# The seam between attention and the second feed-forward layer, and the last block of a macaron layer, reordered

## The chip, the cores and the metric

The kernel runs on one core of a Trainium2 chip. The metric is the device time of one execution in microseconds (us). TensorE (PE) multiplies, VectorE (DVE), ScalarE (ACT) and GpSimd (POOL) do the elementwise work, SyncE (SP) issues the DMAs.

## The reference

A macaron block over 2 sequences of 1024 tokens with 256 features, all in float32: half a feed-forward layer, attention, half a feed-forward layer.

```python
x = x + 0.5 * ffn(layernorm(x), W1, W2, W3)
x = x + attn(layernorm(x), Wqkv, bqkv, Wo, bo)
x = x + 0.5 * ffn(layernorm(x), W1, W2, W3)

def ffn(x, W1, W2, W3):            # hidden size 1024
    hidden = silu(x @ W1.T) * (x @ W3.T)
    return fwht(hidden) @ W2.T     # Walsh-Hadamard transform over the hidden axis

def attn(x, ...):                  # 16 heads of 16
    scores = k @ q.T / 4
    scores = triu(scores) - 10000 * tril(ones, k=-1)
    return (softmax(scores) @ v) @ Wo + bo
```

The Hadamard transform is folded into W2 once, at the start of the kernel.

## The kernel before

**Tiling.** The 2048 tokens are four blocks (chunks) of CH = 512 tokens, c = 0 to 3; the hidden axis is eight parts of 128, hc = 0 to 7. Every product is made from operands cut into a high and a low part, in three passes (high x high, high x low, low x high).

**A feed-forward layer** (feed_forward on every engine) goes through the 4 x 8 = 32 pairs of block and hidden part, numbered k. up (L500 to 512) makes twelve products of 512 columns: six of w1 into ps_gate, six of w3 into ps_lin, each with its part's bank hc % 2. ScalarE takes silu of the gate into u (L891). VectorE multiplies u by ps_lin (product, L1175). ScalarE copies u to its high part uh (hidden_hi, L897). VectorE subtracts for the low part ul (hidden_lo, L1180). Then down (L514 to 527) makes twelve products of 256 columns into ps_down, a step later than up: TensorE's order is up(k + 1), down(k). After the last hidden part VectorE adds ps_down to the tokens x (add_residual, L1142 to 1147), and SyncE stores the block (L452 to 455), 512 KB a block. Beside the hidden parts of one block stands what the next block needs (following, L849 to 857): transposes of its attention output (att_transposes, L478), the output projection, and the transposes of its normalised tokens (norm_transposes, L470), which VectorE and ScalarE then cut into xt.

**Attention** goes in eight units (2 sequences x 4 groups of 4 heads) of NSTEP = 12 steps each. A step s is a pair of query block and key tile; it has scores (L711, two pairs of heads, into the two halves of a PSUM pair), exponentials on ScalarE (L1032), on diagonal tiles a mask on GpSimd (L1509), and values (L724, into ps_o, one step later). In the last unit the loop of body (L798 to 836) runs over t = 0 to 8, with steps s = 3 to 11. Steps 4 to 8 have 512 columns, 9, 10 and 11 have 384, 256 and 128; steps 8 to 11 are diagonal. When ps_o is full, ScalarE copies it to o_raw (copy_o, L1042), TensorE transposes it into a ring bank (an "ot" item, L708), VectorE reads the bank (dsum and num, L1343 to 1348), and GpSimd scales it (L1529).

**The seam.** All orders are written out by hand, in one program per engine with semaphores between them. The last unit's spare places take the second layer's preparation for block 0: the token transposes at t = AT_SLOT, the output projection at t = WO_SLOT, the norm transposes at t = OUT_SLOT (L301, L809 to 815). After the loop (L829 to 836) come the up products of (block 0, part 0), the values of step 11 and the last "ot" item:

```python
                if last:
                    pe.wait_ge(xt_lo, fill_no("OUT", 0) + 1)
                    pe.wait_ge(xt_hi, fill_no("OUT", 0) + 1)
                    pe.wait_ge(ring_free, ring0 + pos)
                    up(NC * NH, 0, 0)
                    values(UNITS * NSTEP - 1, NSTEP - 1, par, unit)
                    ring_item(("ot", 1, 0, 0), 1, ring0 + pos, unit, par, unit)
```

The ring banks 0 to 2 and ps_o are the same PSUM banks as ps_gate and ps_lin, so up(part 1) needs the last "ot" bank read (the wait for ring_free, L845). The tiles u, uh and ul share memory with o_raw and num, so the first product on VectorE waits for GpSimd's last scaling (o_done, L1412).

## Time and profile before

| what | value |
|---|---|
| median of 3 runs | 618.66 us (618.59 to 619.07) |
| the profiled execution's own time | 618.91 us |
| its span, first to last instruction | 617.2 us |
| mean granted TensorE clock | 0.995 |
| TensorE busy | 594.5 us, 96% |
| VectorE busy | 408.7 us, 66% |
| ScalarE busy | 291.9 us, 47% |
| GpSimd busy | 145.3 us, 24% |

The span is the time inside the execution that the trace covers; 1.7 us of the execution's time lie outside it. Times of rows are counted from the span's start. A group or timeline row gives start, duration, engine, line of the kernel, operation, output<-inputs and, in brackets, how long the engine sat idle before it and whose instruction ended that. TensorE's instructions overlap: the next starts before the modelled end of the one before, so the distance of two starts is what one costs.

### The profile page before, as it was taken

To read this page: it belongs to the slowest core of one execution; us is meant where nothing else is said; L and a number is where in the kernel's file an instruction comes from. 1 tells how busy PE (TensorE), PEld (TensorE's weight loads), DVE (VectorE), ACT (ScalarE), POOL (GpSimd) and SP (SyncE) were. 2 spreads that over 40 slices of the span, in tenths; PEclk is the share of its full clock that TensorE was granted. 3 is DMA by queue.
4 is the path that set the end of the run, shared out by engine and by line. 5 is a ranking of instruction groups with operands and counts; after the bars stand their busy time and mean duration, and the time that the engine had idled before them with its cause. 6 is when DMAs were issued, how large, how long until landed. Compare 5 with 4: busy or idle time off the path is not lost.

```text
span 617.2 us, 11638 instructions
## 1 busy us (share of the span) xinstructions
PE 594.5 (96%) x3890; PEld 401.5 (65%) x3890; DVE 408.7 (66%) x795; ACT 291.9 (47%) x440; POOL 145.3 (24%) x229
## 2 busy tenths in 40 slices
PE   9999999999799989999999999999999999999996
PEld 4778888888677533434343434343537889898885
DVE  6775665663769767888788888888643653546433
ACT  4533333323453656566666666665574332333231
POOL 1054100000355641424242414242420100100000
PEclk9999999999999989999999999999999999999999
DMA  8400000000277232212020202020000000000101
GB/s 297 151 2 1 1 0 0 1 1 1 64 204 193 53 96 61 78 28 79 26 77 26 77 26 77 26 53 2 2 0 1 2 33 2 2 34 0 35 0 35
DMA packets 26482, 28.53 MB, mean 46 GB/s; under 512 B 4176, under 2 KB 23632, under 8 KB 26448
## 3 DMA queue, kind: packets, MB, share of 16 engines
q1 hardware_dynamic: 26448, 28.08, 15.9%
q8 instruction: 21, 0.34, 0.2%
q14 instruction: 13, 0.11, 0.1%
HBM read 19.48 MB, written 8.39 MB: 45 GB/s over the span
## 4 chain that ended last, share of the span: by engine, by line
PE 87%; DVE 6%; ACT 2%; issue 2%; DMA 1%; POOL 1%; SPq 0%; DVEq 0%; POOLq 0%
PE bank L508 28%; PE pair L523 14%; PE bank L735 12%; PE pair L720 11%; PE bank L693 10%; PE pair L648 2%; PE bank L699 2%; DVE mp L1320 2%; PE pair L467 2%; PE pair L495 1%; PE bank L708 1%; ACT probs L1032 1%; PE bank L676 1%; PE bank L679 1%; POOL stage L1482 1%
## 5 line engine op out<-in xcount | busy, mean ns | idle before, releaser
L1320 DVE TENSOR_REDUCE mp<-bank 128x1 f32<-128x512 f32 (+3 forms) x304 | 182.2, 655 | 40.1 <-PE bank L699 23.7
L508 PE MATMUL bank<-xt,w 128*128 128x512 f32 (+1 forms) x768 | 187.8, 393 | 1.0 <-DVE w L1169 0.7
L1032 ACT ACTIVATE probs<-pair 128x1024 f32<-128x1024 f32 (+1 forms) x192 | 150.1, 813 | 72.4 <-PE pair L720 71.3
L508 PEld LDWEIGHTS bank<-xt,w 128*128 128x128 f32 x768 | 140.1, 188 | 29.4 <-DVE w L1169 1.1
L523 PE MATMUL pair<-w,uh 128*128 128x256 f32 x512 | 102.4, 283 | 1.6 <-DVE ul L1180 1.6
L693 PE MATMUL bank<-ks,qs 96*128 96x512 bf16 (+3 forms) x384 | 99.0, 327 | 2.3 <-DMA ks<-parts 1.1
L720 PE MATMUL pair<-qs,ks 99*128 99x512 bf16 (+3 forms) x384 | 93.9, 329 | 1.4 <-ACT probs L1032 1.3
L897 ACT CAST uh<-u 128x512 fp32r<-128x512 f32 x64 | 39.7, 620 | 110.8 <-DVE u L1175 100.7
L1175 DVE TENSOR_TENSOR u<-u,bank 128x512 f32<-128x512 f32 x64 | 43.8, 684 | 69.9 <-PE bank L508 69.2
L523 PEld LDWEIGHTS pair<-w,uh 128*128 128x128 f32 x512 | 83.8, 191 | 4.5 <-DVE ul L1180 2.0
L735 PE MATMUL bank<-probs,vg 128*32 128x512 f32 (+3 forms) x768 | 83.0, 504 | 2.2 <-ACT probs L1032 2.0
L1180 DVE TENSOR_TENSOR ul<-u,uh 128x512 fp32r<-128x512 f32 x64 | 44.4, 694 | 45.6 <-ACT uh L897 45.6
L720 PEld LDWEIGHTS pair<-qs,ks 99*128 99x128 bf16 x384 | 27.5, 98 | 71.9 <-ACT probs L1032 50.8
L523 PE MATMUL pair<-w,ul 128*128 128x256 f32 x256 | 72.4, 283 | 0.0
L891 ACT ACTIVATE u<-bank 128x512 f32<-128x512 f32 x64 | 38.3, 599 | 70.7 <-PE bank L508 70.7
L1509 POOL TENSOR_SCALAR_AFFINE_SELECT probs<-probs 128x512 f32<-128x512 f32 x64 | 40.8, 638 | 118.8 <-ACT probs L1032 118.7
L693 PEld LDWEIGHTS bank<-ks,qs 96*128 96x128 bf16 x384 | 34.0, 97 | 35.0 <-DVE mp L1320 9.7
L1448 POOL TENSOR_SCALAR ve<-mv 128x4 f32<-128x4 f32 x12 | 2.8, 230 | 203.1 <-DVE mv L1096 203.1
L523 PEld LDWEIGHTS pair<-w,ul 128*128 128x128 f32 x256 | 48.9, 191 | 2.5 <-issue 0.2
L699 PE MATMUL bank<-tri_b,ident_b 128*128 128x128 bf16 x256 | 43.1, 219 | 0.0
L735 PEld LDWEIGHTS bank<-probs,vg 128*32 128x32 f32 x768 | 15.3, 108 | 27.9 <-issue 20.5
L1482 POOL TENSOR_TENSOR stage<-r,stage 128x512 bf16<-128x512 f32 x16 | 18.6, 1166 | 45.2 <-ACT stage L981 45.2
(126 smaller groups left out, 507.1 us busy)
## 6 DMA issues: line engine op xcount, KB each, us to landing
parts<-stage SPq DMA_DIRECT2D x32, 192.0 KB, 2.7
qs<-parts SPq DMA_DIRECT2D x16, 192.0 KB, 2.9
qs<-parts SPq DMA_DIRECT2D x48, 64.0 KB, 2.7
ks<-parts SPq DMA_DIRECT2D x16, 192.0 KB, 3.0
ks<-parts SPq DMA_DIRECT2D x48, 64.0 KB, 2.6
x<-in_x SPq DMA_DIRECT2D x4, 512.0 KB, 9.2
out_tokens<-x SPq DMA_DIRECT2D x4, 512.0 KB, 3.0
w_raw<-in_w2t SPq DMA_DIRECT2D x1, 1024.0 KB, 7.2
```

The source lines that it names most:

```text
L508: last = nc.tensor.matmul(ps[hc % 2][:], w[:, wp, d, hc * P:(hc + 1) * P], xt[:, bass.ds(c, 1), xp, d, :].rearrange("p o t -> p (o t)"), s ...
L523: last = nc.tensor.matmul(ps_down[:, t // 2, (t % 2) * D:(t % 2 + 1) * D], lhs[:, hc % 2, t * P:(t + 1) * P], w2[:, wp, hc, :], start=hc = ...
L693: last = nc.tensor.matmul(out[:, k * n:(k + 1) * n], qs[0:SROWS, par, a // TPC, h + k, (a % TPC) * P:(a % TPC + 1) * P], ks[0:SROWS, par, ...
L699: last = nc.tensor.matmul(out[:, (k + 1) * n - P:(k + 1) * n], ident_b[:], tri_b[:], start=False, stop=True, skip_group_check=True)
L720: last = nc.tensor.matmul(ps_s[p][:, hh, 0:CH - q0], ks[:, par, j // TPC, h, (j % TPC) * P:(j % TPC + 1) * P], qs[:, par, c, h, q0:CH], st ...
L735: last = nc.tensor.matmul(ps_o[VW * h:VW * (h + 1), q0:CH], vg[:, par, j, h, :], probs[:, s % RING, h, 0:CH - q0], start=j == 0, stop=j * ...
L897: nc.scalar.copy(uh[:, hc % 2, :], u[:, hc % 2, :]).then_inc(uh_done, 1)
L1032: nc.scalar.activation(probs[:, s % RING, 2 * p:2 * p + 2, 0:CH - q0], ps_s[p][:, :, 0:CH - q0], ACT.Exp, scale=SCALE).then_inc(p_done, 1)
L1175: nc.vector.tensor_tensor(u[:, hc % 2, :], u[:, hc % 2, :], ps_lin[hc % 2][:], ALU.mult).then_inc(u_done, 1)
L1180: nc.vector.tensor_tensor(ul[:, hc % 2, :], u[:, hc % 2, :], uh[:, hc % 2, :].bitcast(F32), ALU.subtract).then_inc(ul_done, 1)
L1320: nc.vector.reduce_max(mp[:, at:at + heads], src[:, 0:heads * n].rearrange("p (h n) -> p h n", n=n), AX.X).then_inc(ring_free, 1)
L1509: nc.gpsimd.affine_select(out=tile, in_=tile, compare_op=ALU.is_ge, fill=0.0, base=0, pattern=[[0, GH], [1, P]], channel_multiplier=-1).th ...
```

## The change

In the last unit the norm transposes of block 0 move from t = 6 to t = 5. The six w1 products of (block 0, part 0) move into the loop, at t = UP_SLOT = 7, between the scores of step 10 and the values of step 9; the six w3 products stay after the loop. The token transposes of block 1 move ahead of the last "ot" item. In the last block of the second layer, hidden part 7, the product, the copy to uh and the subtraction for ul are made in halves of 256 tokens, the down products wait for each half, the residual is added by halves and the block is stored in two DMAs of 256 KB. Five semaphores are new; of the other instructions only their line numbers change.

```diff
-        AT_SLOT, WO_SLOT, OUT_SLOT = 0, 2, 6
+        AT_SLOT, WO_SLOT, OUT_SLOT, UP_SLOT = 0, 2, 5, 7
...
-            for c in range(NC):
+            out_t = out_d.rearrange("(t p) n -> p t n", p=P)
+            for c in range(NC - 1):
                 sp.wait_ge(res_added, RES["FF2"] + c + 1)
-                sp.dma_start(chunk_of(out_d.rearrange("(t p) n -> p t n", p=P), c), chunk_of(x, c)
-                             ).then_inc(out_sent, 16)
-            sp.wait_ge(out_sent, 16 * NC)
+                sp.dma_start(chunk_of(out_t, c), chunk_of(x, c)).then_inc(out_sent, 16)
+            for half in range(2):
+                tiles = slice((NC - 1) * TPC + 2 * half, (NC - 1) * TPC + 2 * half + 2)
+                sp.wait_ge(last_added, half + 1)
+                sp.dma_start(out_t[:, tiles, :], x[:, tiles, :]).then_inc(out_sent, 16)
+            sp.wait_ge(out_sent, 16 * (NC + 1))
...
-            def up(k, c, hc):
+            def up(k, c, hc, sides_of=(0, 1)):
...
+            def final_down():
+                hc = NH - 1
+                for half in range(2):
+                    pe.wait_ge(last_ul, half + 1)
+                    for t in (2 * half, 2 * half + 1):
+                        for n, (wp, up_) in enumerate(PASSES):
+                            lhs = (uh, ul)[up_]
+                            last = nc.tensor.matmul(ps_down[:, half, (t % 2) * D:(t % 2 + 1) * D],
+                                                    lhs[:, hc % 2, t * P:(t + 1) * P], w2[:, wp, hc, :],
+                                                    start=False, stop=n == 2, skip_group_check=True)
+                    last.then_inc(last_down_done, 1)
...
+                    if last and t == UP_SLOT:
+                        pe.wait_ge(xt_lo, fill_no("OUT", 0) + 1)
+                        pe.wait_ge(xt_hi, fill_no("OUT", 0) + 1)
+                        pe.wait_ge(ring_free, ring0 + pos)
+                        up(NC * NH, 0, 0, (0,))
...
                 if last:
-                    pe.wait_ge(xt_lo, fill_no("OUT", 0) + 1)
-                    pe.wait_ge(xt_hi, fill_no("OUT", 0) + 1)
-                    pe.wait_ge(ring_free, ring0 + pos)
-                    up(NC * NH, 0, 0)
+                    up(NC * NH, 0, 0, (1,))
                     values(UNITS * NSTEP - 1, NSTEP - 1, par, unit)
+                    pe.wait_ge(p_done, 2 * NSTEP * UNITS)
+                    att_transposes(1)
                     ring_item(("ot", 1, 0, 0), 1, ring0 + pos, unit, par, unit)
...
-                    if hc == 0:
+                    if hc == 0 and not (isinstance(c, int) and c == 1):
                         att_transposes(c)
...
-            last_down(1, NC - 1)
+            final_down()
...
-            feed_forward(1, NC - 1, lambda hc: None)
+            feed_forward(1, NC - 1, lambda hc: None, NH - 1)
+            gate(2 * NC * NH - 1, NH - 1)
+            downs_before(act, 1, NC - 1, NH - 1)
+            for half in range(2):
+                cols = slice(half * CH // 2, (half + 1) * CH // 2)
+                act.wait_ge(last_u, half + 1)
+                nc.scalar.copy(uh[:, (NH - 1) % 2, cols], u[:, (NH - 1) % 2, cols]).then_inc(last_uh, 1)
...
-            feed_forward(1, NC - 1, following(NC - 2, None))
-            add_residual("FF2", NC - 1)
+            feed_forward(1, NC - 1, following(NC - 2, None), NH - 1)
+            halves = [slice(half * CH // 2, (half + 1) * CH // 2) for half in range(2)]
+            b = (NH - 1) % 2
+            dve.wait_ge(silu_done, 2 * NC * NH)
+            dve.wait_ge(lin_done, 2 * NC * NH)
+            for cols in halves:
+                nc.vector.tensor_tensor(u[:, b, cols], u[:, b, cols], ps_lin[b][:, cols], ALU.mult).then_inc(last_u, 1)
+            for half, cols in enumerate(halves):
+                dve.wait_ge(last_uh, half + 1)
+                nc.vector.tensor_tensor(ul[:, b, cols], u[:, b, cols], uh[:, b, cols].bitcast(F32), ALU.subtract
+                                        ).then_inc(last_ul, 1)
+            for half in range(2):
+                dve.wait_ge(last_down_done, half + 1)
+                xc = chunk_of(x, NC - 1)[:, 2 * half:2 * half + 2, :]
+                nc.vector.tensor_tensor(xc, xc, ps_down[:, half, :].rearrange("p (a n) -> p a n", a=2), ALU.add
+                                        ).then_inc(last_added, 1)
```

TensorE, last unit, around steps 7 to 9, before (values write bank<-probs,vg, scores pair<-qs,ks, norm transposes bank<-ident,xn):

```order
L735 MATMUL bank<-probs,vg 32x512 [waits p_done]
L735 MATMUL bank<-probs,vg 32x512 x3
L720 MATMUL pair<-qs,ks 128x512 [waits p_done]
L720 MATMUL pair<-qs,ks 128x512
L720 MATMUL pair<-qs,ks 128x512 [waits p_done]
L720 MATMUL pair<-qs,ks 128x512
L735 MATMUL bank<-probs,vg 32x512 [waits p_done]
L735 MATMUL bank<-probs,vg 32x512 x3
L467 MATMUL bank<-ident,xn 128x128 [waits xn_done]
L467 MATMUL bank<-ident,xn 128x128 x7
L720 MATMUL pair<-qs,ks 128x384 [waits p_done]
```

and in the changed kernel:

```order
L755 MATMUL bank<-probs,vg 32x512 [waits p_done]
L755 MATMUL bank<-probs,vg 32x512 x3
L473 MATMUL bank<-ident,xn 128x128 [waits xn_done]
L473 MATMUL bank<-ident,xn 128x128 x7
L740 MATMUL pair<-qs,ks 128x512 [waits p_done]
L740 MATMUL pair<-qs,ks 128x512
L740 MATMUL pair<-qs,ks 128x512 [waits p_done]
L740 MATMUL pair<-qs,ks 128x512
L755 MATMUL bank<-probs,vg 32x512 [waits p_done]
L755 MATMUL bank<-probs,vg 32x512 x3
L740 MATMUL pair<-qs,ks 128x384 [waits p_done]
```

The norm transposes stand before the scores of step 8 instead of step 9, ahead of step 7's values.

TensorE, from step 10's values to the second part's up products, before (up products are bank<-xt,w, "ot" transposes bank<-ident,o_raw, token transposes pair<-ident,o_now):

```order
L735 MATMUL bank<-probs,vg 32x256 [waits p_masked,p_done]
L735 MATMUL bank<-probs,vg 32x256 x3
L508 MATMUL bank<-xt,w 128x512 [waits ring_free,silu_done,xt_hi,xt_lo]
L508 MATMUL bank<-xt,w 128x512 x5
L508 MATMUL bank<-xt,w 128x512 [waits u_done]
L508 MATMUL bank<-xt,w 128x512 x5
L735 MATMUL bank<-probs,vg 32x128 [waits p_masked,p_done]
L735 MATMUL bank<-probs,vg 32x128 x3
L708 MATMUL bank<-ident,o_raw 128x128 [waits o_copied,ring_free]
L708 MATMUL bank<-ident,o_raw 128x128 x3
L467 MATMUL pair<-ident,o_now 128x128 [waits xt_hi,o_taken,xt_lo,o_copied,p_done,ring_free]
L467 MATMUL pair<-ident,o_now 128x128 x7
```

in the changed kernel the six w1 products, between the scores of step 10 and the values of step 9:

```order
L740 MATMUL pair<-qs,ks 128x256 [waits p_done]
L740 MATMUL pair<-qs,ks 128x256
L515 MATMUL bank<-xt,w 128x512 [waits ring_free,silu_done,xt_hi,xt_lo]
L515 MATMUL bank<-xt,w 128x512 x5
L755 MATMUL bank<-probs,vg 32x384 [waits p_masked,p_done]
L755 MATMUL bank<-probs,vg 32x384 x3
```

and there from step 10's values on:

```order
L755 MATMUL bank<-probs,vg 32x256 [waits p_masked,p_done]
L755 MATMUL bank<-probs,vg 32x256 x3
L515 MATMUL bank<-xt,w 128x512 [waits u_done]
L515 MATMUL bank<-xt,w 128x512 x5
L755 MATMUL bank<-probs,vg 32x128 [waits p_masked,p_done]
L755 MATMUL bank<-probs,vg 32x128 x3
L473 MATMUL pair<-ident,o_now 128x128 [waits xt_hi,xt_lo,o_taken,p_done]
L473 MATMUL pair<-ident,o_now 128x128 x7
L728 MATMUL bank<-ident,o_raw 128x128 [waits o_copied,ring_free]
L728 MATMUL bank<-ident,o_raw 128x128 x3
L515 MATMUL bank<-xt,w 128x512 [waits xt_lo,xt_hi,o_copied,silu_done,p_done,ring_free]
L515 MATMUL bank<-xt,w 128x512 x5
```

Six of the twelve up products have gone to before step 9's values, and the token transposes stand ahead of the "ot" transposes. The first up products of part 1 now hold the waits that stood before the token transposes.

VectorE, the end of its program, before:

```order
L1180 TENSOR_TENSOR ul<-u,uh 128x512 [waits uh_done]
L1175 TENSOR_TENSOR u<-u,bank 128x512 [waits lin_done,silu_done]
L1180 TENSOR_TENSOR ul<-u,uh 128x512 [waits uh_done]
L1146 TENSOR_TENSOR x<-x,pair 128x512 [waits down_done]
L1146 TENSOR_TENSOR x<-x,pair 128x512
```

and in the changed kernel:

```order
L1210 TENSOR_TENSOR ul<-u,uh 128x512 [waits uh_done]
L1470 TENSOR_TENSOR u<-u,bank 128x256 [waits lin_done,silu_done]
L1470 TENSOR_TENSOR u<-u,bank 128x256
L1473 TENSOR_TENSOR ul<-u,uh 128x256 [waits last_uh] x2
L1478 TENSOR_TENSOR x<-x,pair 128x512 [waits last_down_done] x2
```

The last product and subtraction are two pieces of 256 columns each, and each residual addition has a wait of its own.

## Rows read from the trace of the kernel before

**Rows 1.** Timeline of all engines, 451 to 464: start, us, engine, line, tiles, [idle before].

```profile
451.62 1.68 DVE L1106 TENSOR_SCALAR xn<-x,mv,rstd 128x256 f32<-128x256 f32 x4 [0.93 <-POOL rstd L1450]
...
453.07 1.27 PE L720 MATMUL pair<-qs,ks 99*128 99x512 bf16 x4
...
455.27 1.09 PE L467 MATMUL bank<-ident,xn 128*128 128x128 f32 x8
455.72 0.64 POOL L1509 TENSOR_SCALAR_AFFINE_SELECT probs<-probs 128x512 f32<-128x512 f32 x1 [3.54 <-ACT probs L1032]
...
456.95 1.07 PE L735 MATMUL bank<-probs,vg 128*32 128x512 f32 x8
457.73 1.29 DVE L1139 TENSOR_TENSOR xt<-bank,xt 128x512 fp32r<-128x512 f32 x2
...
457.94 0.74 PE L720 MATMUL pair<-qs,ks 99*128 99x256 bf16 x4
...
459.09 0.85 PE L735 MATMUL bank<-probs,vg 128*32 128x384 f32 x8 [0.40 <-ACT probs L1032]
...
460.88 3.02 PE L508 MATMUL bank<-xt,w 128*128 128x512 f32 x12
```

**Rows 2.** Timeline of ScalarE alone, 454.4 to 455.4: the exponentials of step 8.

```profile
453.71 1.94 ACT L1032 ACTIVATE probs<-pair 128x1024 f32<-128x1024 f32 x2
```

**Rows 3.** Timeline of all engines, 463.8 to 470.

```profile
463.83 0.42 PE L735 MATMUL bank<-probs,vg 128*32 128x128 f32 x8
464.32 0.59 ACT L1042 COPY o_raw<-bank 128x512 f32<-128x512 f32 x1 [3.46 <-PE bank L735]
...
465.05 0.63 PE L708 MATMUL bank<-ident,o_raw 128*128 128x128 f32 x4 [0.80 <-ACT o_raw L1042]
...
465.81 0.42 DVE L1345 TENSOR_TENSOR num<-bank,em 128x256 f32<-128x256 f32 x1
...
466.28 1.10 PE L467 MATMUL pair<-ident,o_now 128*128 128x128 f32 x8 [0.60 <-DVE num L1345]
...
467.13 2.99 PE L508 MATMUL bank<-xt,w 128*128 128x512 f32 x12
...
468.50 0.69 DVE L1180 TENSOR_TENSOR ul<-u,uh 128x512 fp32r<-128x512 f32 x1 [0.69 <-ACT uh L897]
...
469.96 0.28 PE L523 MATMUL pair<-w,uh 128*128 128x256 f32 x1
```

**Rows 4.** Groups by shape on ScalarE, 300 to 440: the exponentials of 256 columns.

```profile
L1032 ACT ACTIVATE probs<-pair 128x256 f32<-128x256 f32 x18 | 6.9, 384 | 11.2 <-PE pair L720 11.2
```

**Rows 5.** Timeline of all engines, the tail from 608.7.

```profile
608.72 0.69 DVE L1175 TENSOR_TENSOR u<-u,bank 128x512 f32<-128x512 f32 x1 [2.11 <-PE bank L508]
...
609.44 0.62 ACT L897 CAST uh<-u 128x512 fp32r<-128x512 f32 x1 [1.55 <-DVE u L1175]
...
610.09 0.69 DVE L1180 TENSOR_TENSOR ul<-u,uh 128x512 fp32r<-128x512 f32 x1 [0.68 <-ACT uh L897]
...
610.84 0.39 PE L523 MATMUL pair<-w,uh 128*128 128x256 f32 x1 [0.80 <-DVE ul L1180]
...
612.57 1.28 DVE L1146 TENSOR_TENSOR x<-x,pair 128x512 f32<-128x512 f32 x2 [1.79 <-PE pair L523]
613.88 0.37 SPq L454 DMA_DIRECT2D out_tokens<-x  x1
```

**Rows 6.** Window 614.8 to 616.4: busy time of each engine, clock, DMA share, GB/s.

```profile
614.80:616.40 1.60, 0.00 (x0) 0.00 (x0) 0.00 (x0) 0.00 (x0) 0.00 (x0) 0.50 0.96 326
```

**Rows 7.** Waits of SyncE over the span: us in total, times, longest.

```profile
SPq L151 <- DMA out_tokens<-x: 2.5, 1, 2.5
```

**Rows 8.** DMA issues: KB each, us from issue to landing.

```profile
parts<-stage SPq DMA_DIRECT2D x32, 192.0 KB, 2.7
```

**Rows 9.** Window 222 to 226: TensorE's granted clock is the third figure from the end.

```profile
222.00:226.00 4.00, 4.00 (x23) 0.84 (x15) 0.34 (x2) 1.08 (x2) 0.95 (x2) 0.57 0.01 4
```

More of the change, by code:

```diff
@@ L277, in macaron @@
         out_sent = sem("out_sent")
+        last_u, last_uh, last_ul, last_down_done, last_added = (sem("last_u"), sem("last_uh"), sem("last_ul"),
+                                                                sem("last_down_done"), sem("last_added"))
         FILLS = [("IN", 0)] + [f for c in range(1, NC) for f in (("IN", c), ("FF", c - 1))] + [("FF", NC - 1)]
@@ L498, in output_projection @@
                 last.then_inc(wo_done, 1)
-            def up(k, c, hc):
-                for ps, w, freed, done in ((ps_gate, w1, silu_done, gate_done), (ps_lin, w3, u_done, lin_done)):
+            def up(k, c, hc, sides_of=(0, 1)):
+                both = ((ps_gate, w1, silu_done, gate_done), (ps_lin, w3, u_done, lin_done))
+                for ps, w, freed, done in [both[side] for side in sides_of]:
                     if not isinstance(k, int) or k >= 2:
@@ L908, in downs_before, with feed_forward @@
                     eng.wait_ge(down_done, c + (RES["FF"], RES["FF2"])[layer])
-            def feed_forward(layer, c, extra):
-                for hc in range(NH):
+            def feed_forward(layer, c, extra, blocks=NH):
+                for hc in range(blocks):
                     k = (layer * NC + c) * NH + hc
@@ L1241, in _, with feed_forward @@
                 dve.wait_ge(ld_x[c], 16)
-            def feed_forward(layer, c, extra):
-                for hc in range(NH):
+            def feed_forward(layer, c, extra, blocks=NH):
+                for hc in range(blocks):
                     k = (layer * NC + c) * NH + hc
```

## The prediction

> **What bounds the kernel now.** I read the page first: TensorE is busy for 96% of the span (table above), so only the places where TensorE waits, and the work after its last product, can give time. The timeline of all engines shows two such places in what the change touches. The reader should look at the numbers in square brackets: they are the time in which an engine sat idle, and who ended it.
>
> The first place is the **junction** from attention to the second layer. The last value products (step 11 of the last unit) start at 463.83; TensorE then waits 0.80 for ScalarE's copy of ps_o into o_raw, transposes it, waits 0.60 until VectorE has read the result (dsum, num), makes the token transposes of block 1, and starts the products of hidden part 1 at 467.13 [rows 3]. The down products of part 0 follow at 469.96. From there on TensorE waits for nothing until the tail, so what is won at the junction lasts.
>
> The second is the **tail**. After the last up products the chain is VectorE's product, ScalarE's copy, VectorE's remainder, twelve down products (TensorE had waited 0.80 for them), two residual additions, and one store [rows 5]. The store is issued at 613.88 and takes 0.37 to issue; the bytes pass in the window 614.8 to 616.4 at 326 GB/s [rows 6], and SyncE waits 2.5 after the issue [rows 7], so it is over at 613.88 + 0.37 + 2.5 = 616.75, and the span ends at 617.2.
>
> **The change, part by part.** No arithmetic is added or removed: the same products, in another order, and the last block's elementwise work in halves.
>
> *Norm transposes a step earlier.* They now stand before step 8's scores, which start at 453.07. But the normalised tokens are finished at 451.62 + 1.68 = 453.30 [rows 1]. New wait: about 0.28 (to 453.35). The transposes cost 0.85 on TensorE's queue as before (466.28 to 467.13 is one such set [rows 3]). Step 8's scores then start at 454.25 instead of 453.07; their first result reaches ScalarE 0.64 after that (453.07 to 453.71 [rows 1, 2]), at 454.9, and the two exponentials of step 8 take 1.94 [rows 2], to 456.85. GpSimd's mask starts 0.07 later and takes 0.64 [rows 1]; with about 0.15 of signalling, step 8's values can start at 457.7, against 456.95 before [rows 1]. So this part first loses 0.75. What is queued behind it on TensorE is only steps 9 to 11.
>
> *Half of the up products among the steps.* Before, the scores of step 10 began at 457.94 and step 9's values at 459.09 [rows 1]: 1.15 for scores of 256 columns that are worth at most half of the 1.04 to 1.27 that four of 512 columns take, so about 0.6 were a wait for exponentials and mask. Now six products of w1 stand between them. The twelve take 3.02 and leave 2.95 before the next start (460.88 to 463.83 [rows 1, 3]), so six are worth 1.5 and cover that wait wholly. Their input xt is ready: VectorE's fill is two pairs of operations of 1.29, one of which the rows show [rows 1], from 454.3 to 456.95, ahead of 459.1. Before step 10's values some 0.1 to 0.2 more go in the same way, since the mask of step 10 now has longer. Sum for the start of step 11's values: 463.83 + 0.75 - 0.6 - 0.15 = 463.8, and reckoned forwards from 457.7 with each item's own spacing 463.6. I take 463.7, 0.13 earlier, between 463.3 and 464.2 (if either wait is off by its own half).
>
> *Token transposes of block 1 ahead of the o_raw transposes.* The eight transposes (0.85) now fill the 0.80 in which ScalarE copies o_raw, so the o_raw transposes start where they did, 1.22 after step 11's values; the wait of 0.60 for VectorE stays, since hidden part 1 needs the same bank; after it the up products start at once. Gain 467.13 - 466.28 = 0.85 [rows 3]. What is late next: ul of part 0. Its chain (table load, silu, product, cast) hangs on the o_raw copy and is not moved: it ends at 468.50 + 0.69 = 469.19, 5.36 after step 11's values, and the down products need it. TensorE would reach them at 469.96 - 0.85 - 0.13 = 468.98, ul is there at 469.19 - 0.13 + 0.05 = 469.11. So the junction as a whole gives 469.96 - 469.11 = **0.85** (0.3 to 1.2). The extra waits in front of these transposes (xt, o_now, exponentials) are for things done long before.
>
> *Tail by halves.* A half has 256 columns. VectorE's 128x512 product costs 0.69 and a 128x256 one 0.42 (num [rows 3]); ScalarE's 128x512 copy costs 0.62 and its 128x256 exponential 0.38 [rows 4], so I take 0.41. The first half: 608.72 + 0.42 + 0.02 + 0.41 + 0.02 + 0.42 = 610.01, and TensorE, which is free at about 609.9, starts at 610.05 instead of 610.84 [rows 5]. The second half's remainder ends at about 610.4, before TensorE has done six products (0.72), so it runs through and ends after the same 1.71, at 611.74 instead of 612.55. The first residual half (0.68 of the pair's 1.28) lies beside the second six products; the second runs from 611.76 to 612.45. The last store is issued at 612.48 instead of 613.88: **1.40** gained, 0.8 from the chain and 0.6 from the hidden addition.
>
> *Store in halves.* The 512 KB took about 1.6 to pass [rows 6], starting 0.92 after the issue. The first half is issued at 611.7, passes from 612.6 to 613.4, and frees the queues just as the second starts. The second has 0.8 less to pass: **0.75** gained. Bounds: 0, or 0.1 lost, if a store of 256 KB takes as long as one of 512 KB; the nearest row is the 192 KB write to HBM at 2.7, where the last store took 2.9 [rows 7, 8], which read alone would give 0.2. I keep 0.75 because the window shows the bytes themselves filling 1.6 of those 2.9, and the 192 KB writes come in pairs that share the queues. The Trainium skill (DMA: Bandwidth & Descriptors, Rules for kernel authors) speaks against such a cut: coalesce transfers, and two over disjoint halves serialise on the same engines. That is agreed for the bytes, where the sum already lets them follow one another; by its fixed 2 us per DMA paid one after the other, the sum would be that of rival B.
>
> Sum: 0.85 + 1.40 + 0.75 = 3.0. The profiled execution took 618.91, so 615.9; the median of the runs shown, 618.66, is 0.25 lower, so **615.7**.
>
> **Rivals.**
>
> *A. The junction gives nothing.* The two waits at steps 8 and 9 (0.28 for tokens, 0.75 in all for the mask) may be larger, and ScalarE, which works nearly without a break there, cannot catch up. If step 11's values start at 464.5, the ul chain eats all 0.85. For: both waits are new. Against: the covered waits are as large. Time: 615.7 + 0.85 = 616.5. Chance 0.14.
>
> *B. The second store waits for the first.* If it began to pass only when the first had landed, the first (issued 611.7, landed 0.92 + 0.8 + 0.4 later, 613.8) would push the second to 615.9, a tail gain of 0.85 instead of 2.15: 617.0. Against: nothing orders the two, and the parts stores are issued in pairs and still land in 2.7 [rows 8]. Chance 0.08.
>
> *C. The halves cost what the whole costs.* Then the first half is ready at 608.72 + 0.69 + 0.62 + 0.69 = 610.8 as before, and only the addition (0.6) and the bytes (0.75) are won: tail 1.35, time 616.5. The Trainium skill (VectorE: DVE Perf Modes, on the errata of SBUF-source operations) says that each instruction pays a fixed latency again and advises tiles of 512 elements or more, which is this change's opposite. Against: a row has 0.42 for 256 columns beside 0.69 for 512, so the fixed part is some 0.15, not 0.4. Chance 0.06.
>
> *D. Slower: TensorE's clock falls at the junction.* In 222 to 226 the granted clock was 0.57 on average, with TensorE busy throughout: half speed after waits, worth (1 - 0.57) x 4 = 1.7 [rows 9]. Place here: the transposes' wait at 453 and the mask's at 457, two new gaps within 5 us. One such fall gives 617.4. For a time above the old one the half clock has to last over 2 x 3.0 = 6 us, for 0.2% slower over 2 x (3.0 + 1.24) = 8.5, say 10 us: 620.7. Against: the gaps of 0.80 and 0.60 in 3 us at the junction now cost no clock. Chance 0.02 in all.
>
> **How the numbers follow.** The forecast (gain between 2.3 and 3.5) has 0.70. A measurement of this kernel can tell about 0.2% (1.24 us) from no change. The forecast's own bounds are 615.2 to 616.4 (from junction 0.3 to 1.2 and bytes of the store 0.2 to 0.9, not both at their low end); A and C lie at 616.5, B at 617.0. The range 614.9 to 617.0 leaves out D, half of B and some of both ends. Faster by over 0.2% is the forecast, A, C and most of B: 0.94. Within it: rest of B, combinations, a short fall of the clock: 0.04. Slower: 0.02.
>
> **What would show it.** In the changed kernel's timeline: TensorE waits about 0.3 for xn before step 8's scores; step 8's values start 0.7 to 0.8 later in relation to the steps before, step 11's at most 0.3 off the old distance; no gap before the o_raw transposes, one of about 0.6 after them, and one of about 0.1 before the down products of part 0. In the tail: VectorE pieces of 0.42, the down products 0.8 earlier against the last up products, no wait between its halves, the last store issued 1.4 earlier, and the bytes in two stretches of 0.8 that nearly touch. Wrong would be: a gap over 0.5 at the down products of part 0 (A), a pause of over 1 us between the stretches of bytes (B), pieces near 0.6 (C), a granted clock of half between 453 and 470 (D).

## The result, and the profile after

The changed kernel takes 616.89 us (median of 10 executions, 615.58 to 618.14); the kernel before, run beside it, 619.47 (10 executions, 618.09 to 620.60). The ratio is 0.9965, with a 95% interval of 0.9953 to 0.9976: faster by 0.35% (0.24 to 0.47), 2.2 us on 618.66. I had forecast 3.0, or 0.48%, which is just outside the interval: the direction was right and the size too large. The traces of the two kernels, read below, give 2.5, or 0.40%, which is inside it.

The span of the profiled execution is 616.1, only 1.1 less than before. The rest of the gain is there, but hidden: already the output projection of block 0, which lies before everything that the change touches, starts at 445.16 instead of 443.76, 1.40 later. So places are compared by their distance to a fixed start: to that projection in the junction, to the last up products in the tail. Starts are known to 0.01, the end of a span only to 0.1, so distances to the end of a span are good to about 0.05.

The fixed starts in the kernel before, with the up products of part 2:

```profile
443.76 3.13 PE L495 MATMUL bank<-wo,xa 128*128 128x256 f32 x24 [0.57 <-DVE xa L1139]
...
471.39 2.91 PE L508 MATMUL bank<-xt,w 128*128 128x512 f32 x12
...
605.70 2.91 PE L508 MATMUL bank<-xt,w 128*128 128x512 f32 x12
```

The junction in the changed kernel, timeline of all engines (cut where "..." stands):

```profile
445.16 3.14 PE L501 MATMUL bank<-wo,xa 128*128 128x256 f32 x24 [0.57 <-DVE xa L1169]
...
454.76 1.09 PE L473 MATMUL bank<-ident,xn 128*128 128x128 f32 x8 [0.21 <-DVE xn L1136]
...
459.12 1.06 PE L755 MATMUL bank<-probs,vg 128*32 128x512 f32 x8 [0.30 <-ACT probs L1056]
...
460.11 0.61 PE L740 MATMUL pair<-qs,ks 99*128 99x256 bf16 x4
...
460.48 1.63 PE L515 MATMUL bank<-xt,w 128*128 128x512 f32 x6
...
462.04 0.85 PE L755 MATMUL bank<-probs,vg 128*32 128x384 f32 x8
...
463.72 1.66 PE L515 MATMUL bank<-xt,w 128*128 128x512 f32 x6
...
465.31 0.42 PE L755 MATMUL bank<-probs,vg 128*32 128x128 f32 x8
...
465.67 1.09 PE L473 MATMUL pair<-ident,o_now 128*128 128x128 f32 x8
...
466.60 0.60 PE L728 MATMUL bank<-ident,o_raw 128*128 128x128 f32 x4
...
467.80 3.02 PE L515 MATMUL bank<-xt,w 128*128 128x512 f32 x12 [0.60 <-DVE num L1375]
...
470.02 0.69 DVE L1210 TENSOR_TENSOR ul<-u,uh 128x512 fp32r<-128x512 f32 x1 [0.69 <-ACT uh L921]
```

and, TensorE alone, the first down products of part 0 and the up products of part 2:

```profile
470.77 0.39 PE L530 MATMUL pair<-w,uh 128*128 128x256 f32 x1
...
472.30 2.91 PE L515 MATMUL bank<-xt,w 128*128 128x512 f32 x12
```

What the reader is to see: the norm transposes wait 0.21 for xn (start, duration, then in brackets the idle time and its cause). Step 8's values start at 459.12, 13.96 after the projection. Each group of six up products now takes its own 1.56 or 1.59 (460.48 to 462.04, 463.72 to 465.31), 3.15 together, where the twelve took 2.95 [rows 1, 3]. Step 11's values start 20.15 after the projection, against 463.83 - 443.76 = 20.07 before [rows 3]: 0.08 late instead of 0.13 early. The token transposes then fill the time of the copy into o_raw, with no gap, the wait of 0.60 behind the o_raw transposes stays, and the down products of part 0 start at 25.61 instead of 26.20 (469.96 [rows 3]), right when ul is there (470.02 + 0.69 = 470.71). The up products of part 2 start at 27.14; before, they started at 471.39, which is 27.63. So the junction gives 0.49. The distance repeats well: it is 27.12 to 27.15 in all eight profiles that have the whole junction change (the experiments below among them), and 27.63 or 27.64 in the three that have the old junction. From there to the last up products it is 134.31 in both kernels: nothing is lost or won in between.

The tail; the last up products start at 606.61 here and at 605.70 before:

```profile
606.61 2.91 PE L515 MATMUL bank<-xt,w 128*128 128x512 f32 x12
...
609.62 0.75 DVE L1470 TENSOR_TENSOR u<-u,bank 128x256 f32<-128x256 f32 x2 [2.11 <-PE bank L515]
...
610.13 0.71 ACT L1111 CAST uh<-u 128x256 fp32r<-128x256 f32 x2 [1.34 <-DVE u L1470]
...
610.57 0.76 DVE L1473 TENSOR_TENSOR ul<-u,uh 128x256 fp32r<-128x256 f32 x2 [0.19 <-ACT uh L1111]
...
611.05 0.39 PE L562 MATMUL pair<-w,uh 128*128 128x256 f32 x1
...
612.07 1.40 DVE L1478 TENSOR_TENSOR x<-x,pair 128x512 f32<-128x512 f32 x2 [0.74 <-PE pair L562]
...
612.79 1.09 SPq L461 DMA_DIRECT2D out_tokens<-x  x2
```

The window in which the last store's bytes pass (the last two columns are the share of the DMA engines and GB/s), and SyncE's last wait:

```profile
613.60:615.20 1.60, 0.00 (x0) 0.00 (x0) 0.00 (x0) 0.00 (x0) 0.00 (x0) 1.00 0.97 321
```

```profile
SPq L151 <- DMA out_tokens<-x: 1.8, 1, 1.8
```

The down products begin 4.44 after the last up products began, against 5.14 before (610.84 [rows 5]). The pair of additions spans 612.07 to 613.47, and the two issues end at 612.79 + 1.09 = 613.88 with 0.37 for the last, so the last store is issued at about 613.5, 6.89 after that start instead of 8.18: 1.29. The 512 KB pass in one stretch, from 613.6 to 615.2 at 321 GB/s, the second store's right behind the first's. The span ends 9.49 after the last up products began instead of 11.50: the tail gives 2.01. Junction and tail together: 2.5.

### The profile page after: what moved, and what is told of

Same layout as the page of the kernel before. It is cut to its first block, busy times and chain, and to the rows that moved or that the text cites. A ratio compares the mean times of both kernels' runs of the same rounds, so it can differ in the third digit from the quotient of the medians.

```text
span 616.1 us, 11643 instructions
## 1 busy us (share of the span) xinstructions
PE 595.5 (97%) x3890; PEld 403.0 (65%) x3890; DVE 409.3 (66%) x797; ACT 292.0 (47%) x441; POOL 144.6 (23%) x229
## 4 chain that ended last, share of the span: by engine, by line
PE 87%; DVE 6%; ACT 2%; issue 2%; POOL 1%; DMA 1%; SPq 1%; DVEq 0%; POOLq 0%; ACTq 0%
PE bank L515 28%; PE pair L530 14%; PE bank L755 11%; PE pair L740 10%; PE bank L713 9%; PE pair L668 3%; PE bank L719 2%; PE pair L473 2%; DVE mp L1350 2%; PE pair L501 1%; PE bank L728 1%; ACT probs L1056 1%; PE bank L680 1%; PE bank L473 1%; PE bank L696 1%
## 5 line engine op out<-in xcount | busy, mean ns | idle before, releaser
L530 PE MATMUL pair<-w,uh 128*128 128x256 f32 x504 | 100.8, 284 | 0.8 <-DVE ul L1210 0.8
```

The source lines that it names most:

```text
L530: last = nc.tensor.matmul(ps_down[:, t // 2, (t % 2) * D:(t % 2 + 1) * D], lhs[:, hc % 2, t * P:(t + 1) * P], w2[:, wp, hc, :], start=hc = ...
```

## The experiments

### Each part by itself

junction_only is the changed kernel with SyncE's, ScalarE's and VectorE's tail as before:

```diff
-            final_down()
+            last_down(1, NC - 1)
...
+            add_residual("FF2", NC - 1)
```

> The change without its tail. Theory from the trace of the changed kernel (junction worth 0.50: step 11's values 0.1 late, the down products of part 0 held by ul): the distance from the scores of step 7 to the last up products shrinks by 0.5 against the kernel before; times 0.5 lower at equal clock, ratio 0.999. Rival, my prediction: 0.85. Second theory, on the spread: runs fall into two groups some 1.7 to 2.0 apart, in either kernel, by whether TensorE's clock falls once or twice ahead of the change (mean granted clock near 0.997 to 0.995 or near 0.994 to 0.992); then both groups appear here too.

Measured: 618.98, ratio 0.9992 (0.9980 to 1.0004). By the trace the up products of part 2 start 27.15 after the projection, as with the whole change (27.14), and the tail is the old one (11.46). So 0.5; the ratio alone could not have told 0.5 from nothing, but it excludes more than 1.2. The times fall into two groups, of which more below: six executions from 617.8 to 618.5 and six from 619.5 to 620.2, with mean clocks of 0.993 to 0.996 and 0.991 to 0.994.

tail_only keeps the tail and takes the junction back (OUT_SLOT = 6, the twelve up products and the token transposes where they were).

> The change without its junction. Theory: from the start of the last up products to the end of the span 9.5 instead of 11.5, so 2.0 less at equal clock, ratio 0.9968; junction and tail add up to the whole change. Rival: the tail loses something to the junction's absence and is not 2.0.

Measured: 617.81, ratio 0.9964 (0.9952 to 0.9976). By the trace the junction is the old one (27.64) and the end of the span comes 9.47 after the last up products began. The parts add up: 0.49 + 2.03.

### What the slot moves and the split are worth

tokens_only keeps of the junction the token transposes alone:

```diff
-        AT_SLOT, WO_SLOT, OUT_SLOT, UP_SLOT = 0, 2, 5, 7
+        AT_SLOT, WO_SLOT, OUT_SLOT, UP_SLOT = 0, 2, 6, 7
...
-                    up(NC * NH, 0, 0, (1,))
+                    up(NC * NH, 0, 0)
                     values(UNITS * NSTEP - 1, NSTEP - 1, par, unit)
                     pe.wait_ge(p_done, 2 * NSTEP * UNITS)
                     att_transposes(1)
```

> The change without its slot moves: norm transposes at t = 6 and all twelve up products of part 0 after the loop, as before; only the token transposes stand ahead of the o_raw transposes (and the tail is as changed). Theory: the slot moves and the split give nothing (they moved step 11's values 0.07 later); so here those start at the old distance, the up products of part 1 come 0.85 earlier, the down products of part 0 wait about 0.1 for ul, and the up products of part 2 come 0.55 to 0.6 earlier, 0.05 to 0.1 better than the whole change's 0.50. Rival (the slot moves carry the gain): 0.3 or less.

One profiled execution (616.27). TensorE's timeline, with the projection at the top:

```profile
443.62 3.13 PE L501 MATMUL bank<-wo,xa 128*128 128x256 f32 x24 [0.52 <-DVE xa L1167]
...
463.68 0.42 PE L755 MATMUL bank<-probs,vg 128*32 128x128 f32 x8
464.04 1.09 PE L473 MATMUL pair<-ident,o_now 128*128 128x128 f32 x8
464.97 0.60 PE L728 MATMUL bank<-ident,o_raw 128*128 128x128 f32 x4
466.17 3.02 PE L515 MATMUL bank<-xt,w 128*128 128x512 f32 x12 [0.60 <-DVE num L1373]
469.14 0.39 PE L530 MATMUL pair<-w,uh 128*128 128x256 f32 x1
```

Step 11's values start 20.06 after the projection, the down products of part 0 at 25.52, the up products of part 2 at 470.68, which is 27.06: the junction gives 0.57, more than the whole change's 0.49. The profile of best, which has the same junction, gives 27.07.

slots_only has the moves and the split, and the token transposes behind the o_raw transposes again:

```diff
-                    pe.wait_ge(p_done, 2 * NSTEP * UNITS)
-                    att_transposes(1)
                     ring_item(("ot", 1, 0, 0), 1, ring0 + pos, unit, par, unit)
```

> The change with the token transposes back behind the o_raw transposes; slot moves and split stay, tail as changed. Theory: the waits of 0.80 and 0.60 are back, step 11's values are 0.07 later, the junction gains nothing: up products of part 2 are 0.0 to 0.1 later than before. Rival, my prediction: 0.13 earlier.

One profiled execution (617.23):

```profile
444.01 3.14 PE L501 MATMUL bank<-wo,xa 128*128 128x256 f32 x24 [0.57 <-DVE xa L1167]
...
464.15 0.43 PE L755 MATMUL bank<-probs,vg 128*32 128x128 f32 x8
465.37 0.63 PE L728 MATMUL bank<-ident,o_raw 128*128 128x128 f32 x4 [0.80 <-ACT o_raw L1064]
466.61 1.09 PE L473 MATMUL pair<-ident,o_now 128*128 128x128 f32 x8 [0.60 <-DVE num L1373]
```

The two waits of 0.80 and 0.60 are back, step 11's values start at 20.14, and the up products of part 2 at 27.72, 0.09 later than in the kernel before. So all of the junction's gain is the reordered transposes; the norm transposes' move and the split up products together cost 0.08. No run has one of these two without the other; their shares are read from the trace in the account below.

### The tail's terms

one_store is the changed kernel with a single store after both additions:

```diff
-            for half in range(2):
-                tiles = slice((NC - 1) * TPC + 2 * half, (NC - 1) * TPC + 2 * half + 2)
-                sp.wait_ge(last_added, half + 1)
-                sp.dma_start(out_t[:, tiles, :], x[:, tiles, :]).then_inc(out_sent, 16)
+            sp.wait_ge(last_added, 2)
+            sp.dma_start(chunk_of(out_t, NC - 1), chunk_of(x, NC - 1)).then_inc(out_sent, 16)
```

> The changed kernel with one store of 512 KB after both residual halves. Theory: the second residual half ends as before, the store of 512 KB lands 2.9 after its issue instead of 2.2, so 0.7 more from the last up products to the end: 10.2 instead of 9.5. Rival (the two stores cost as much as one): 9.5.

One profiled execution (618.09); the store:

```profile
613.05 0.37 SPq L459 DMA_DIRECT2D out_tokens<-x  x1
```

The last up products started at 606.15, so the store is issued at 6.90, as in the changed kernel, and the span ends at 10.25 instead of 9.49. Two stores are worth 0.76. That fits the window of the changed kernel above, in which the bytes of both pass without a pause (DMA share 0.97), so what else a store takes overlaps.

whole_pieces makes the product, the copy and the subtraction of the last part whole again (one piece instead of two on VectorE and ScalarE; TensorE waits for that one).

> The changed kernel with product, copy and subtraction of the last part whole again; down products, residual and store stay in halves. Theory: the first down products start 0.7 later (the chain is 0.69 + 0.62 + 0.69 again instead of 0.42 + 0.41 + 0.42), at 5.14 instead of 4.44 after the last up products began, and everything behind is 0.7 later. Rival C: 0.2 or less.

One profiled execution (617.93):

```profile
608.98 0.69 DVE L1468 TENSOR_TENSOR u<-u,bank 128x512 f32<-128x512 f32 x1 [2.11 <-PE bank L515]
...
609.76 0.62 ACT L1109 CAST uh<-u 128x512 fp32r<-128x512 f32 x1 [1.61 <-DVE u L1468]
...
610.41 0.69 DVE L1471 TENSOR_TENSOR ul<-u,uh 128x512 fp32r<-128x512 f32 x1 [0.74 <-ACT uh L1109]
...
611.16 0.38 PE L562 MATMUL pair<-w,uh 128*128 128x256 f32 x1 [0.85 <-DVE ul L1471]
...
612.88 1.08 SPq L461 DMA_DIRECT2D out_tokens<-x  x2
```

The last up products started at 605.97, so the down products start at 5.19 instead of 4.44, and the span ends at 10.23: the elementwise halves are worth 0.74, as expected.

quarters goes further, and adds and stores by token tile:

```diff
-            for half in range(2):
-                dve.wait_ge(last_down_done, half + 1)
-                xc = chunk_of(x, NC - 1)[:, 2 * half:2 * half + 2, :]
+            for t in range(TPC):
+                dve.wait_ge(last_down_done, t // 2 + 1)
+                xc = x[:, (NC - 1) * TPC + t, :]
...
-                sp.dma_start(out_t[:, tiles, :], x[:, tiles, :]).then_inc(out_sent, 16)
+                sp.dma_start(out_t[:, (NC - 1) * TPC + t, :], x[:, (NC - 1) * TPC + t, :]).then_inc(out_sent, 16)
```

> The changed kernel with the last residual and store by token tiles: four additions of 256 columns, four stores of 128 KB. Theory (from the first store on, the bytes bound the tail: they pass without a break from 613.6 to 615.2 in the changed kernel): the first store is issued 0.27 earlier (0.42 instead of 0.69 for its addition), the bytes begin and end 0.27 earlier, 9.2 instead of 9.5 from the last up products to the end. Rival (the last addition bounds): its pair takes 0.78 to 0.85 instead of 0.69, while the last store has 0.38 less to pass, so 9.3 too; if each store pays a fixed cost in turn, over 9.7.

One profiled execution (616.05). Additions and stores, and the window of the bytes:

```profile
609.81 1.46 DVE L1477 TENSOR_TENSOR x<-x,pair 128x256 f32<-128x256 f32 x4 [0.73 <-PE pair L561]
...
610.26 1.81 SPq L460 DMA_DIRECT2D out_tokens<-x  x4
```

```profile
611.00:613.00 2.00, 0.00 (x0) 0.00 (x0) 0.27 (x1) 0.00 (x0) 0.00 (x0) 1.00 0.78 260
```

The last up products started at 604.35. The first store is issued at 5.91 instead of 6.18, as expected, and its bytes begin about 0.3 earlier, but they end where they ended before, some 8.65 after that start: 2.0 for what passed in 1.6, at 260 GB/s. Four issues take 1.81 on SyncE, some 0.45 each, and a quarter of the 1.6 is 0.4, so the DMA engines run dry between pieces (share 0.78 against 0.97). The span ends at 9.85, about 0.4 later than with halves. The bytes explain at most 0.05 of that; the rest lies between SyncE's last wait and the end of the span, and what it is stays open. The expectation was wrong: beyond halves the bytes end no earlier, because the issues set their pace.

### Why the runs spread

Times of one kernel differ by up to 2.5 here, as much as the change is worth. The executions of the kernel before fall into two groups: of 22 beside junction_only, nine lie at 618.2 to 619.1 and thirteen at 619.9 to 620.7. The three that I had before the prediction were all of the lower one. The granted clock (third column from the end) in two windows of the changed kernel's profile, 168 to 172 and 224 to 228:

```profile
168.00:172.00 4.00, 3.05 (x12) 2.77 (x13) 2.15 (x5) 1.66 (x3) 1.72 (x2) 0.61 0.40 103
224.00:228.00 4.00, 3.91 (x24) 0.91 (x17) 0.33 (x2) 1.11 (x3) 0.72 (x2) 0.64 0.01 4
```

and in the first of them in the kernel before:

```profile
168.00:172.00 4.00, 3.11 (x18) 2.73 (x19) 2.94 (x7) 2.19 (x4) 1.78 (x2) 1.00 0.40 102
```

Before this stretch TensorE waits 2.4 for VectorE's xn, in both kernels; then the clock fell to half in one profile and not in the other. The first row is of the kernel before, the second of the changed one, whose transposes take nearly twice as long:

```profile
168.89 1.09 PE L467 MATMUL bank<-ident,xn 128*128 128x128 f32 x8 [2.39 <-DVE xn L1106]
...
168.95 1.97 PE L473 MATMUL bank<-ident,xn 128*128 128x128 f32 x8 [2.38 <-DVE xn L1136]
```

That fall is the 1.40 by which the changed kernel was late at 445. The second window, 224 to 228, shows the fall that both profiles have [rows 9].

fill_first is the changed kernel with products whose result nobody reads, in that wait:

```diff
                 if n == 0:
+                    for _ in range(9):
+                        nc.tensor.matmul(ps_gate[0][:], w1[:, 0, 0, 0:P], w1[:, 0, 0, 0:CH], start=True, stop=True)
                     norm_transposes("FF", NC - 1, GATE_BANKS)
```

> The changed kernel with nine extra products of 128x512 (operands w1, result overwritten by the transposes behind them) in TensorE's wait of 2.4 at 166.5. Theory (the spread is a fall of the clock after that wait, which comes in some executions and not in others): no execution has a half clock between 168 and 173, mean clock about 0.997 in all, all times near 615.8, and the interval of the ratio gets narrow. Rival (the spread comes from elsewhere, the clock is only its witness): two groups as before, or all times 0 to 0.3 higher for the products added.

Measured: 616.42 (614.47 to 617.10, six executions), ratio 0.9945 (0.9928 to 0.9963).

```profile
168.00:172.00 4.00, 3.68 (x21) 2.87 (x20) 2.94 (x7) 2.28 (x4) 1.88 (x2) 1.00 0.39 102
222.00:226.00 4.00, 4.00 (x21) 0.70 (x13) 0.18 (x1) 1.09 (x2) 0.79 (x2) 0.50 0.02 4
```

The fall at 168 is gone, but the times are not at one place: one execution ran at a mean clock of 1.00 and took 614.47, one at 0.997 and took 615.47, four at 0.994 and took 616.4 to 617.1. In the profile, one of these four, the fall at 222 lasted longer than before (0.50 through the whole window, against 0.57 [rows 9]). So the second fall is uncertain too, and my expectation held for the place and not for the times.

fill_both has five more such products in first_scores, ahead of the first values:

```diff
+                if s == 1:
+                    for _ in range(5):
+                        nc.tensor.matmul(ps_o[:], w1[:, 0, 0, 0:P], w1[:, 0, 0, 0:CH], start=True, stop=True)
                 if s > 0:
                     values(s - 1, s - 1, 0, 0)
```

> As fill_first, and five more such products (result overwritten by the values behind them) in TensorE's wait of 1.61 at 220, after which the profile of both kernels shows the half clock from 222 to 225.5. Theory: that fall goes too, mean clock 1.00 until the end, and some 1.3 to 1.7 less than fill_first: about 614.3. Rival: the fall comes anyway, a little later, since the waits of 0.99 and 0.34 ahead of it are left; then the time is as fill_first's.

Measured: 614.64 (614.21 to 614.81, six executions), ratio 0.9921 (0.9907 to 0.9935).

```profile
168.00:172.00 4.00, 3.68 (x21) 2.88 (x20) 2.94 (x7) 2.24 (x4) 1.83 (x2) 1.00 0.39 101
222.00:226.00 4.00, 3.90 (x39) 1.93 (x40) 1.21 (x3) 1.49 (x4) 1.14 (x2) 1.00 0.01 2
```

The clock is full everywhere until TensorE's last product, and the times lie within 0.6. fill_second has the five products alone.

> The changed kernel with only the five extra products in the wait of 1.61 at 220 (results overwritten). Theory (two independent falls of the clock, the one near 169 in some executions, the one near 222 in nearly all of them): two groups stay, near 614.5 and near 616.3, clock 1.00 to 0.999 and 0.997. Rival (the fall at 222 only follows from the one at 169, or the fill merely delays it): as the changed kernel, 615.8 and 617.8.

Measured: 615.83 (614.47 to 617.13), ratio 0.9943 (0.9923 to 0.9963): two executions at 614.5 and 614.7 with clocks of 1.00 and 0.999, four at 615.7 to 617.1 with 0.996 or 0.997. Its profile has the first fall and not the second:

```profile
168.00:172.00 4.00, 2.96 (x11) 2.76 (x12) 2.24 (x6) 1.58 (x3) 1.63 (x2) 0.58 0.42 108
222.00:226.00 4.00, 3.55 (x28) 1.29 (x26) 1.85 (x4) 1.75 (x3) 1.85 (x3) 1.00 0.32 86
```

So the falls are two, and each comes or not by itself. The profile of quarters, which has no extra products, shows the first alone too:

```profile
168.00:172.00 4.00, 3.12 (x14) 2.69 (x15) 2.94 (x7) 1.59 (x3) 1.78 (x2) 0.76 0.40 102
222.00:226.00 4.00, 2.69 (x23) 0.87 (x23) 1.82 (x5) 1.63 (x3) 1.84 (x4) 1.00 0.31 82
```

Of the ten profiles without products in the first wait, six have the first fall; of the ten without products in the second, nine have the second; no profile has a fall where its wait was filled. By the start of the projection the first costs 1.40 in one pair of profiles (445.16 against 443.76) and 0.97 in another (443.09 in fill_second against 442.12 in fill_both), the second 1.66 (443.76 in the kernel before, 442.10 in before_filled, below).

before_filled puts the fourteen products into the kernel before, which gives the change's size without the spread.

> The kernel before, with the fourteen extra products of fill_both (results overwritten) and nothing of the change. Theory: the clock stays at 1.00 here too, the times lie in a band of about 0.6, near 614.6 + 2.5 = 617.1 (the junction's 0.50 and the tail's 2.00 as the traces have them); the difference to fill_both is then the change without the clock's spread. Rival, my prediction of 3.0 for the change: 617.6.

Measured: 617.21 (616.71 to 617.68, nine executions), ratio 0.9965 (0.9953 to 0.9978).

```profile
168.00:172.00 4.00, 3.68 (x21) 2.84 (x21) 2.94 (x7) 2.09 (x4) 1.67 (x2) 1.00 0.40 105
222.00:226.00 4.00, 3.91 (x40) 1.92 (x41) 1.21 (x3) 1.53 (x4) 1.10 (x2) 1.00 0.02 4
```

617.21 - 614.64 = 2.57 for the change, with no fall of the clock while TensorE works on either side; the traces' 0.49 + 2.01 = 2.50 is within 0.1 of it, and my 3.0 would have given 617.6. The agreement is better than its evidence: fill_both and before_filled did not run beside each other but on different chips, and before_filled's times lie 1.0 apart, not 0.6 as expected.

best is tokens_only with quarters and both fills.

> The changed kernel without its slot moves and split, with quarters and with the fourteen extra products of fill_both (results overwritten). Theory, all by adding: fill_both's 614.6, 0.07 less for the junction, 0.2 to 0.3 less for the quarters: 614.3, clock 1.00. Rival: the same as fill_both, 614.6.

Measured: 614.86 (five executions from 614.74 to 615.13; a sixth took 2025.59 and is left out), ratio 0.9929 (0.9912 to 0.9946). It is no better than fill_both: the junction gained its 0.07 (27.07), and the quarters lost about 0.4 (9.87). fill_both has the lowest median, but the two intervals overlap. The one with the token transposes alone, halves and both fills wasn't run.

## Why the prediction was right or wrong, point by point

**What bounds the kernel: right.** TensorE from the junction to the tail is unchanged to the hundredth (134.31), and what was won at both places lasted to the end.

**The junction: the reordered transposes right, the term of 0.85 mis-sized, it is 0.49.** The wait for tokens and the late mask came as worked out (step 8's values 0.77 later against 0.75). What failed is the step "the twelve take 3.02 and leave 2.95, so six are worth 1.5": two separate groups of six cost 1.56 and 1.59, 3.15 together. These 0.20 are nearly all of the 0.21 between step 11's values 0.13 early, as forecast, and 0.08 late. The ul chain bounded the down products as predicted; it took 5.40 instead of 5.36 from step 11's values. And I had read the gain at the start of the down products, while they themselves now take 1.53 instead of 1.43: the first product after the wait for ul costs 0.22 to the next start, in a running row 0.11. 0.85 - 0.21 - 0.04 - 0.10 = 0.50. Part of this could have been seen before: tail and junction of the old trace both show it, a row of 0.39 for the product that had waited [rows 5] beside 0.28 for the one that hadn't [rows 3]. Rival A (step 11's values 0.7 late, nothing gained) is out: they are 0.08 late.

**The slot moves as cover: the sign was wrong.** I had them as worth 0.13; slots_only has them at 0.09 lost, and tokens_only, without them, is better by 0.08. The waits were there and were covered, even by more than I had taken: from step 10's scores to what follows it was 1.15 [rows 1] and is 0.37, and from step 11's scores to step 10's values it was 0.44 and is 0.33, together 0.89. But the norm transposes now stand ahead of step 8's scores and wait 0.21 for their own input there, so that step 8's exponentials, mask and values, and all behind them, came 0.77 later, and the second group of up products cost 0.20: 0.77 + 0.20 - 0.89 = 0.08.

**The tail by halves: 1.29 instead of 1.40.** The pieces themselves take 0.42, 0.41 and 0.42, as forecast, but from one start to the next it is 0.51, 0.44 and 0.48 instead of 0.44, 0.43 and 0.46. Most of the 0.10 is the handover from VectorE's product to ScalarE's copy: 0.09 in place of 0.02. It isn't a price of halves, as whole_pieces has it too (609.67 to 609.76), where the old tail has 0.03 (609.41 to 609.44 [rows 5]); why was not tested. The Trainium skill's rule (VectorE: DVE Perf Modes, the errata of SBUF-source operations), that each instruction pays its fixed latency again, is in these numbers: the two halves of the product take 0.75 where the whole took 0.69. But by whole_pieces the halves still win 0.74, since what counts is when the first half is ready. Rival C is out.

**The store by halves: 0.70 to 0.76 against 0.75.** The window had told that the bytes were 1.6 of the 2.9, and one_store confirms it. Rival B is out: the bytes of both stores pass in one stretch. The Trainium skill (DMA: Bandwidth & Descriptors, Rules for kernel authors) advises to coalesce many small transfers, and not to cut one into two over disjoint halves of the partitions. These stores are cut by tokens: two of 256 KB won 0.76 against one, while four of 128 KB ended no earlier than two. One step of the prediction's working is off here: a fixed 2 us per DMA paid twice is not rival B's sum, as with 0.8 for each half's bytes the second store would land at 611.7 + 2.8 + 2.8 = 617.3, not at 615.9.

**The clock.** Rival D, a fall at the junction, didn't happen in any of the 14 profiles. But the clock was what the prediction missed otherwise: I took three times within 0.5 of each other as the kernel's own, and they were one of two groups. The changed kernel's executions fall into two groups of five, with medians of 615.73 and 617.82; the lower one is what 615.7 had been worked out for. That it is met to 0.03 is luck: 618.66 less the 2.5 that the traces show is 616.2. Over both groups the change is 0.35%. The range of 614.9 to 617.0 holds the median of 616.89, but it was built on 618.66; the kernel before took 619.47 beside this run, 0.9965 of that is 617.3, and this lies above the range.

Why the same wait of 2.4 lets the clock fall in one execution and not in the next was not tested.

## What to carry to other kernels

At the end of a kernel, the first piece's readiness and the bytes behind the last issue count: halves won 2.0 of a tail of 11.5. Quarters brought the last byte no further forward, because each store's issue (0.45) took longer than its bytes (0.4). Filling a wait by splitting a running group of matmuls isn't free: one more group cost 0.20. Nor is moving work ahead of products that other engines wait for: the norm transposes made the values behind them 0.77 late. Here the two ate a cover of 0.89, while a whole group with its inputs long ready, moved into a wait, gave all of the junction's gain. Before predicting below 0.5%, compare the granted clock over the waits of several executions; filling two waits with products whose result nobody reads was worth about as much as the whole change.

## What the runs showed of the hardware

Nine products of 128x512 in a wait of 2.4 and five in one of 1.6 kept TensorE's clock at 2.4 GHz where it otherwise fell to 1.2 GHz in six and in nine of ten profiles. In the kernel before they gave 0.35% (0.9965, before_filled), as much as the whole change; on top of the change the ratio went from 0.9965 to 0.9921. The falls came after a wait of 2.4, and after waits of 0.99, 0.34 and 1.61 in a row, and not in every execution; no profile has one after the waits of 0.80 and 0.60 at the junction. The Trainium skill (TensorE: Matmul & The Clock Gate, Why this matters for your kernels) warns against idle gaps between bursts of matmuls, and the trace agrees, at the gaps of 2.4 and less named here.
